# Attention values with probabilities as the stationary operand, query-major

## The diff under test

Probabilities become the stationary operand: a unit's values are one matmul for each 128 queries and each 128 keys, with 130 columns moving (128 values and two columns of ones), and the output has queries on the partitions, the row sum in column 128. Three query blocks of a job share one PSUM bank (two alternate), the fourth is in a single bank, `bank[2]`, which held the row sums before; its matmuls of a job's first unit are issued with the second unit. The addition of the halves, the ones matmul, and ScalarE's Ln and Exp go; VectorE takes reciprocals of the sums and scales. The store to DRAM is token-major, 256-byte pieces. In the output projection each 128-token tile is loaded (512 KB), turned by 16 transposes on TensorE and copied out of PSUM by VectorE in two copies of 128x1024 bf16; the first tile is turned in the last slots of attention. GpSimd writes the ones columns. The buffers move in SBUF; the schedule of side parts is the same.

```diff
-            def values / row_sums (before)
-                    mm = e.matmul(bank[T % 2][:, c:512], vbuf[P % 2][...128 columns...],
-                                  pring[:, p0 + c:p0 + 512], ...)
...
+            def block_values(un, b, first):
+                u, P, T = un["u"], un["P"], un["T"]
+                acc = bank[2][:, 0:VW1] if b == 3 else bank[T % 2][:, b * VW1:(b + 1) * VW1]
+                for half in range(2):
+                    v0 = ((2 * un["m"] + half) * 2 + un["hh"]) * VW1
+                    p0 = (u % PR) * 1024 + half * 512 + b * 128
+                    mm = e.matmul(acc, pring[:, p0:p0 + 128], vbuf[P % 2][:, v0:v0 + VW1],
+                                  start=(first and half == 0), stop=(u == block_last[(T, b)] and half == 1),
+                                  skip_group_check=True)
+                return mm
             def values(un):
...
+                if un["k"] == 1:
+                    if T >= 1:
+                        e.wait_ge(sO3, T)
+                    block_values(units[u - 1], 3, True).then_inc(sPV, 1)
+                e.wait_ge(sExp, u + 1)
+                order = [b for b in range(r, 3 if un["first"] else 4)]
+                if un["diag"]:
+                    order = order[1:] + order[:1]
+                for n, b in enumerate(order):
+                    if un["diag"] and b == r:
+                        e.wait_ge(sMk, mask_no[u])
+                    mm = block_values(un, b, un["first"] and n == 0)
+                if not un["first"]:
+                    mm.then_inc(sPV, 1)
...
+            def turn_half(n, half):
+                k = 2 * n + half
+                if k >= 2 or half:
+                    e.wait_ge(sAcp, k - 1 if n else 1)
+                dst = bank[half if n else 0][:].bitcast(BF16)
+                for j in range(8):
+                    c0 = (half * 8 + j) * 128
+                    mm = e.transpose(dst[:, j * 128:(j + 1) * 128], atm[n % 2][:, c0:c0 + 128], idn_b[:])
+                mm.then_inc(sAtr, 1)
...
-                for un in sum_slots.get(s, []):
-                    row_sums(un)
...
-            e.wait_ge(sO, NJ)
-            e.wait_ge(sLn1, NJ)
+            e.wait_ge(sExp, NU)
...
             def normalise(T):
-                e.wait_ge(sRl, T + 1)
+                A, C, o = bank[T % 2], bank[2], (T % 2) * 4
+                a0 = (T % 4) * 512
+                e.wait_ge(sPV, jobs[T]["last"] + 1)
...
+                e.reciprocal(rs[:, o + 3:o + 4], C[:, VD:VD + 1])
+                e.reciprocal(rs[:, o:o + 3], bass.AP(A, VD, [[512, 128], [VW1, 3]])).then_inc(sRec, 1)
+                e.wait_ge(sRec, T + 1)
+                e.tensor_scalar(out=astage[:, a0 + 384:a0 + 512], in0=C[:, 0:VD], scalar1=rs[:, o + 3:o + 4],
+                                scalar2=None, op0=ALU.mult).then_inc(sO3, 1)
+                e.tensor_tensor(out=by_three(astage, a0), in0=bass.AP(A, 0, [[512, 128], [VW1, 3], [1, VD]]),
+                                in1=bass.AP(rs, o, [[16, 128], [1, 3], [0, VD]]), op=ALU.mult).then_inc(sO, 1)
...
             for s in range(NU + 3):        # VectorE
                 if s < NU:
                     if units[s]["diag"]:
                         diagonal(units[s])
-                    pair_sum(units[s])
+                if s - 2 in job_end:
+                    normalise(job_end[s - 2])
                 for ev in by_slot.get(s - 1, []):
                     evict(ev)
...
-                if s - 3 in job_end:       # ScalarE
-                    inverse(job_end[s - 3])
```

More of the change, by code:

```diff
@@ L103, in side_schedule @@
     return slots, events, by_slot
[L106 to L114, removed]
 def build_program(cfg):
@@ L140, in build_program @@
     PR = 6
+    VW1 = VD + 2
     nc = bass.Bass("TRN2", target_bir_lowering=False)
@@ L159, in build_program @@
     q_sc = nc.dram_tensor("q_sc", [NP, 2, 128, TOK], BF16, kind="Internal")
-    attn_sc = nc.dram_tensor("attn_sc", [H, 128, TOK], BF16, kind="Internal")
+    attn_sc = nc.dram_tensor("attn_sc", [NTL, 128, H * VD], BF16, kind="Internal")
     x2_sc = nc.dram_tensor("x2_sc", [NTH, 128, D], F32, kind="Internal")
@@ L166, in build_program @@
     q_a = q_sc.ap()
-    attn_a = attn_sc.ap()
     with ExitStack() as st:
@@ L184, in build_program @@
         epsb = at("epsb", 1, F32)
+        qm = at("qm", NP * NJB, F32)
+        bnd = at("bnd", NP * NJB, F32)
+        kpm = at("kpm", 16, F32)
+        kab = at("kab", 16, F32)
+        kmx = at("kmx", 4, F32)
+        ksq = at("ksq", 2, BF16)
+        kb2 = at("kb2", 2, F32)
+        rs = at("rs", 16, F32)
         common = place[0]
@@ L196, in build_program @@
         keven = [at("keven0", S, BF16), None]
-        vbuf = [at("vbuf0", NT * 256, BF16), None]
+        vbuf = [at("vbuf0", NT * 2 * VW1, BF16), None]
         qslot = [at("qslot0", 2 * TOK, BF16), None]
[L199 to L205, removed]
         a2_base = place[0]
@@ L249, in build_program @@
         kodd[1] = at("kodd1", S, BF16)
-        vbuf[1] = at("vbuf1", NT * 256, BF16)
+        vbuf[1] = at("vbuf1", NT * 2 * VW1, BF16)
         qslot[1] = at("qslot1", 2 * TOK, BF16)
         pring = at("pring", PR * 1024, BF16)
-        padd = at("padd", PR * 512, BF16)
-        lnl = at("lnl", 2 * 512, F32)
-        rl = at("rl", 2 * 512, F32)
+        spot(163)
         dmask = at("dmask_s", 256, BF16)
@@ L260, in build_program @@
         wo_bf = at("wo_bf", ICC * D, BF16)
-        attn_b = [at("attn_b0", ICC * 512, BF16), at("attn_b1", ICC * 512, BF16)]
+        spot(80)
+        atm = [at("atm0", ICC * 128, BF16), at("atm1", ICC * 128, BF16)]
+        afm = [at("afm0", ICC * 128, BF16), at("afm1", ICC * 128, BF16)]
         x2 = at("x2", NTH * D, F32)
@@ L310, in build_program @@
             sem("sVmm"), sem("sVev"), sem("sBmm"), sem("sB2"), sem("sB3"), sem("sB4"), sem("sBnd"))
-        sS, sExp, sMk, sPV, sPair, sSums = (
-            sem("sS"), sem("sExp"), sem("sMk"), sem("sPV"), sem("sPair"), sem("sSums"))
-        sLn1, sRl, sO = sem("sLn1"), sem("sRl"), sem("sO")
+        sS, sExp, sMk, sPV, sOnes = (sem("sS"), sem("sExp"), sem("sMk"), sem("sPV"), sem("sOnes"))
+        sRec, sO3, sO = sem("sRec"), sem("sO3"), sem("sO")
         sAst = [sem(f"sAst{k}") for k in range(4)]
         sWo, sWoM, sX2 = sem("sWo"), sem("sWoM"), sem("sX2")
-        sAttL = [sem("sAttL0"), sem("sAttL1")]
+        sAtm = [sem("sAtm0"), sem("sAtm1")]
+        sAtr, sAcp = sem("sAtr"), sem("sAcp")
         sXc = [sem(f"sXc{k}") for k in range(NTH)]
@@ L363, in build_program @@
         slots, events, by_slot = side_schedule(units, jobs, NP, NK, NV)
-        sum_slots = sum_schedule(units, jobs)
         job_end = {jb["last"]: jb["T"] for jb in jobs}
+        block_last = {(jb["T"], b): max(un["u"] for un in units if un["T"] == jb["T"] and un["c"] <= 128 * b)
+                      for jb in jobs for b in range(4)}
         pair_last = [max(un["u"] for un in units if un["P"] == P) for P in range(NP)]
@@ L384, in build_program, with by_three @@
                 mask_no[un["u"]] = n_mask
+        def by_three(tile, off):
+            return bass.AP(tile, off, [[tile.shape[1], 128], [128, 3], [1, 128]])
         def two(tile, off, n):
@@ L390, in build_program @@
         tile_of = [12, 13, 14, 15, 8, 9, 10, 11, 0, 1, 2, 3, 4, 5, 6, 7]
+        TURN0 = jobs[NJ - 1]["first"] + 4
         GG = SUPC * NSL
@@ L529, in values @@
             def values(un):
-                u, P, T, c = un["u"], un["P"], un["T"], un["c"]
+                u, P, T = un["u"], un["P"], un["T"]
+                r = un["c"] // 128
                 if u == 0 or pair_last[P - 1] + 1 == u:
                     e.wait_ge(sVev, NV * (P + 1))
+                    e.wait_ge(sOnes, min(P, 1) + 1)
                 if un["first"] and T >= 2:
                     e.wait_ge(sO, T - 1)
-                if un["diag"]:
-                    e.wait_ge(sMk, mask_no[u])
-                else:
-                    e.wait_ge(sExp, u + 1)
@@ L539, in values @@
-                for half in range(2):
[L540 to L553, removed]
+                if un["k"] == 1:
+                    if T >= 1:
+                        e.wait_ge(sO3, T)
+                    block_values(units[u - 1], 3, True).then_inc(sPV, 1)
@@ new lines, in values, with turn @@
+                e.wait_ge(sExp, u + 1)
+                order = [b for b in range(r, 3 if un["first"] else 4)]
+                if un["diag"]:
+                    order = order[1:] + order[:1]
[5 more added lines that the diff above has]
+                    mm.then_inc(sPV, 1)
+            def turn(n):
+                e.wait_ge(sAtm[n % 2], 16 * (n // 2 + 1))
+                for half in range(2):
+                    turn_half(n, half)
@@ L564, in tensor_program @@
                     values(units[s - 1])
-                for un in sum_slots.get(s, []):
-                    row_sums(un)
                 for ev, part in slots.get(s, []):
                     side(ev, part)
```

(81 more changed lines are left out.)

## What the kernel has to compute

```python
scores = jnp.einsum('bhqd,bhkd->bhqk', q_full, k_full) * scale
scores = jnp.where(causal[None, None], scores, jnp.finfo(scores.dtype).min)
probs = jax.nn.softmax(scores, axis=-1)
attn = jnp.einsum('bhqk,bhkd->bhqd', probs, v)
out = jnp.transpose(attn, (0, 2, 1, 3)).reshape(b, s, H * V_DIM)
return out @ Wo          # x + this; then layernorm, silu(gate) * up, down, + x
```

## The kernel as it stood

| what | us |
|---|---|
| three runs | 4361.54, 4379.98, 4704.49; median 4379.98 |
| profiled execution: its own time; span of its slowest core | 4359.79; 4357.9 |
| PE busy, of the span | 4215.2 (97%) |
| DVE, ACT busy | 1814.2 (42%), 1072.6 (25%) |
| ACT exponentials, L986, x640 | 609.9 |
| PE row sums, L552, x640 | 201.3 |
| DVE addition of the two halves, L812, x640 | 240.4 |
| ACT Ln and Exp of the sums, L994 and L996, x64 each | 38.2 and 40.3 |
| granted clock of the eight cores | 0.993 to 0.995 |

### One profiled run, no edit

How to read it: one execution, slowest core, us unless ns; L and a number is a source line. 1 busy time by engine, 2 the same in 40 slices (tenths; PEclk the granted TensorE clock), 3 DMA queues, 4 the chain that set the end, 5 groups by cost and what they waited for, 6 DMA issues and landing times.

```text
span 4357.9 us, 60739 instructions; the slowest of 8 cores (4350.4 to 4357.9 us)
## 1 busy us (share of the span) xinstructions
PE 4215.2 (97%) x20816; PEld 1983.2 (46%) x20816; DVE 1814.2 (42%) x3230; ACT 1072.6 (25%) x1362; POOL 202.6 (5%) x342
## 2 busy tenths in 40 slices
PE   5998999999999999999999999999999999999999
PEld 3444444444444444444444444444444444444444
DVE  4324766666665332332332332342243343233233
ACT  3332128888889422000000000000000000000000
POOL 0001110000000000000000000000000000000000
PEclk9999999999999999999999999999999999999999
DMA  9375210000003745345346336438635535534533
GB/s 216 101 154 130 78 51 21 20 22 22 21 21 72 220 152 93 63 77 98 58 71 97 65 65 96 72 59 201 109 68 98 106 68 92 93 59 75 99 59 97
DMA packets 109893, 374.43 MB, mean 86 GB/s; under 512 B 10656, under 2 KB 55840, under 8 KB 83104
## 3 DMA queue, kind: packets, MB, share of 16 engines
q0 software_dynamic: 43920, 227.82, 32.5%
q1 hardware_dynamic: 58768, 136.43, 9.8%
q10 hardware_dynamic: 6912, 6.29, 0.5%
HBM read 545.88 MB, written 52.43 MB: 137 GB/s over the span
## 4 chain that ended last, share of the span: by engine, by line
PE 89%; DVE 5%; ACT 2%; issue 2%; DMA 1%; DVEq 0%; ACTq 0%; POOL 0%; SPq 0%; POOLq 0%
PE psW L623 20%; PE psW L628 20%; PE bank L643 15%; PE psW L425 6%; PE psW L597 5%; PE stg L643 5%; PE psW L525 4%; PE psW L495 4%; PE bank L542 3%; PE stg L473 2%; ACT pring L986 2%; PE bank L552 2%; DMA xring<-x 1%; PE stg L464 1%; DVE kab L732 1%
## 5 line engine op out<-in xcount | busy, mean ns | idle before, releaser
L623 PE MATMUL psW<-xn,wgu 128*128 128x512 bf16 x4096 | 925.8, 379 | 2.9 <-ACT xn L1014 1.7
L628 PE MATMUL psW<-xn,wgu 128*128 128x512 bf16 x4096 | 925.8, 379 | 0.0
L877 DVE TENSOR_TENSOR gated<-silu,psW 128x512 bf16<-128x512 f32 x256 | 176.1, 688 | 1576.0 <-PE psW L628 1566.5
L1026 ACT ACTIVATE silu<-psW 128x512 f32<-128x512 f32 x256 | 152.9, 597 | 2461.1 <-PE psW L623 2461.0
L643 PE MATMUL bank<-wd_bf,gated 128*128 128x512 bf16 x3072 | 704.8, 379 | 0.0
L986 ACT ACTIVATE pring<-psW,bnd 128x1024 bf16<-128x1024 f32 (+3 forms) x640 | 609.9, 983 | 135.7 <-PE psW L525 87.6
L623 PEld LDWEIGHTS psW<-xn,wgu 128*128 128x128 bf16 x4096 | 400.5, 98 | 486.4 <-issue 3.5
L628 PEld LDWEIGHTS psW<-xn,wgu 128*128 128x128 bf16 x4096 | 400.9, 98 | 483.2
L901 DVE TENSOR_TENSOR x<-bank,x 128x512 f32<-128x512 f32 x744 | 513.1, 692 | 129.0 <-DVE x L901 108.6
L643 PEld LDWEIGHTS bank<-wd_bf,gated 128*128 128x128 bf16 x3072 | 300.6, 98 | 362.4
L542 PE MATMUL bank<-pring,vbuf 128*128 128x512 bf16 (+3 forms) x1280 | 340.7, 348 | 0.0
(11 more groups left out here) (112 smaller groups left out, 2464.2 us busy)
## 6 DMA issues: line engine op xcount, KB each, us to landing
wgu<-wgu POOLq DMA_DIRECT2D x128, 1024.0 KB, 33.2
wd_bf<-wdT POOLq DMA_DIRECT2D x128, 512.0 KB, 12.2
xring<-x SPq DMA_DIRECT2D x32, 1024.0 KB, 9.9
x<-x SPq DMA_DIRECT2D x16, 1024.0 KB, 10.5
y<-x SPq DMA_DIRECT2D x15, 1024.0 KB, 12.3
attn_sc<-astage SPq DMA_DIRECT2D x64, 128.0 KB, 1.8
wo_bf<-wo POOLq DMA_DIRECT2D x16, 512.0 KB, 14.9
x_sc<-x SPq DMA_DIRECT2D x8, 1024.0 KB, 5.1
```

Of the source, the lines that this page charges most:

```text
L623: mm = e.matmul(psW[:, s * 512:(s + 1) * 512], wgu[k % 8][:, dcx * 128:(dcx + 1) * 128], xn2[:, dcx * TH + s * 512: dcx * TH + (s + 1) * 512],
L628: mm = e.matmul(psW[:, (2 + s) * 512:(3 + s) * 512], wgu[k % 8][:, D + dcx * 128: D + (dcx + 1) * 128], xn2[:, dcx * TH + s * 512: dcx * T ...
```

## Timing with the edit

The kernel now needs 0.85% less time.

| | before | after |
|---|---|---|
| undisturbed runs, us | 4358.4 to 4380.0 | 4324.1, 4324.1, 4325.1 |
| ratio of these, 95% interval | | 0.9915 [0.9894, 0.9937] |
| span of core 5, us | 4355.3 | 4315.6 |
| attention: first exponential to first Wo matmul, core 5 | 624.0 to 1450.8: 826.8 | 621.2 to 1392.6: 771.4 |
| output projection: first to last Wo matmul, core 5 | 237.1 | 255.6 |

The change makes the kernel 0.85% faster, some 37 us. The median of all seven runs after it, 4554.64 us, is higher only because in four of them one die or both ran at a lower granted clock, the profiled one among them (cores 0 to 3 at 0.94, cores 4 to 7 at 0.99); so core 5 is read here, on the undisturbed die.

The account below looks back on a forecast made before the run. Attention was taken as TensorE-bound (busy 766.5 of 827 us): 102 us of stream and 25 us of eviction waits off, 15 us of stalls on, 112 us shorter. Output projection adds 17 us: net 95 us off, 4275 us, range 4225 to 4340 us.

Parts of the forecast that it names:

- TensorE's stream falls by about 102 us: Attention: removing row sums saves 116 us, values as 130-column matmuls cost 245 us against 232 us, leaving 623 us of stream.
- The rival that had short matmuls at 75 ns and a wait of 1.5 us a job for the single bank of the fourth block: Attention values and 64 jobs: 83 and 96 us come back, kernel about 4455 us; chance of slower 0.04.
- Eviction waits mostly go, 25 us: Attention: VectorE loses 240 us of additions and no longer holds evictions behind an exponential, so some 25 us of waits go.
- ScalarE and TensorE stall each other for 15 us: Attention: a full exponential takes 1.113 us, a full unit's TensorE work averages 1.13 us; stalling in turns adds 15 us.
- Output projection plus 17 us: Output projection: 240 transposes at 55 ns add 13 us on TensorE; with handovers and loads, 17 us.

## Afterwards

### Why the prediction was wrong

The kernel became 37 us faster, ratio 0.9915 [0.9894, 0.9937], where 95 us were forecast, 4275 us in a range of 4225 to 4340 us. The direction was right, and the undisturbed runs (4324 us) lie in the range, which was wider than the forecast gain; the size was off by more than half, mostly because of one step. In what follows, side parts are the pieces of the next head pair's K and V projection that TensorE does between units of attention, and an eviction is VectorE's emptying of the PSUM bank that they fill.

**TensorE's stream falls by about 102 us: held.** Row sums of 116 us went. Eight value matmuls of 130 columns, each with its own weight load, start 0.46 us before what follows, 57 to 58 ns each against 56 ns forecast. With the row sums left out of the old kernel and nothing put in their place, attention took 753 us against 771 us with the whole change, so query-major values cost 18 us, 13 us forecast; the stream fell by about 98 us. The rival that had short matmuls at 75 ns and a wait of 1.5 us a job for the single bank of the fourth block did not happen: 57 to 58 ns, and TensorE's waits of the stage have none for that bank.

**Eviction waits mostly go, 25 us: this step failed, and it is the main cause.** They rose from 47 to 71 us, a difference of 48 us to the forecast in a stage that came out 57 us too long (55 us gained, 112 us forecast). The prediction argued that VectorE would evict sooner without its additions. But it had evicted as soon already: the first copy of a K eviction began on average 0.55 us after the start of the last K matmul in the old kernel and 0.50 us in the new one, which over the 56 of them is 3 us and not 25. One K eviction is 2.1 us of VectorE instructions on one PSUM bank, which the next K event needs again, and row sums were part of what TensorE did meanwhile. Three full slots with such an event took 4.45 us before and 4.26 us after, though three row sums of 0.22 us had gone: only the sum between the two parts of the projection stood in the loop of projection and eviction, and the other two had kept TensorE busy while VectorE evicted. TensorE's own work in these slots is 4.10 us before and 3.52 us after, which is what they took with short evictions, so the eviction held them back by 0.35 us before and by 0.74 us after. In the new kernel they still took 4.26 us with ScalarE's exponentials cut short, and 3.55 us with one of the three eviction instructions moved behind the release of the bank.

With the evictions cut to a sixteenth of their columns, a head pair with side parts fell from 98.9 to 88.0 us in the new kernel and from 105.1 to 97.0 us in the old one. With that cut in both kernels the change gained 72 us in attention instead of 55 us; these 17 us and the 25 us that the prediction added make 42 of the 57 missing us. That the K waits come from removing the sums and not from the new matmuls is shown by the old kernel without its sums: 41.7 us at the K bank, 40.9 us in the new kernel, 26.6 us in the old. The waits for V evictions did not rise in that run (15.3 us; 15.5 us in the old kernel, 22.9 us in the new one); what raised them was not taken apart.

**ScalarE and TensorE stall each other for 15 us: right in direction, too small, and argued from averages.** TensorE's waits for the exponential rose from 7 to 18 us, but with the evictions cut in both kernels the 72 us gained are still 15 us short of the 87 us that stream and this charge alone would give. The prediction set ScalarE's 1.113 us for a full exponential beside 1.13 us of TensorE work averaged over units. Exponentials in a row start only 1.01 us apart, though (two in 2.12 us), and TensorE's work in a full slot without a side part went from 1.08 us, five passes of 0.215 us, to about 0.89 us. In the last head pair, which has no side parts, 28 of the 79 distances between exponentials were 1.07 or 1.08 us and 33 were 1.01 to 1.05 us before; 59 are 1.00 or 1.01 us now. So where TensorE had set the pace 0.07 us of a row sum's 0.22 us came back, and where ScalarE had, nearly nothing; the rest came around the ends of jobs, where ScalarE's Ln and Exp of the sums went too. This pair gained 7.8 us of about 12 us of stream and stands at 76.5 us over 75 us of exponentials; with exponentials cut short it fell to 68.8 us. In pairs with side parts the same cut gave 1.4 us, and 3.1 us once the evictions were short.

**Output projection plus 17 us: held.** It took 255.6 us instead of 237.1 us, 18.5 us more.

The sum for attention: 98 us of stream off, 23 us of eviction waits and 10 us of exponential waits on, leaves 65 us; 55 us were measured. The last 10 us (TensorE filling again after more waits would be one candidate) were not taken apart.

### What to carry to other kernels

Before work is taken off the bound engine, ask what each piece of it covers: where another engine empties a single buffer meanwhile, the piece is worth nothing once the work between one filling and the next is shorter than the emptying (here two of three row sums a K event). Price it by kind of slot, not by the stage's average, since each kind may end on another engine. And shortening the visible wait by moving instructions later on the same in-order engine gives back only what no other consumer behind them needs (moving the K maximum behind the release of its bank was to give 38 us and gave 8 us).

### What the runs showed of the hardware

VectorE copied 128x1024 bf16 out of PSUM in 0.68 us (32 copies, 0.672 to 0.692 us), no longer than 128x512 float32 (0.69 us). The Trainium skill, "VectorE: DVE Perf Modes", section "Why PSUM operands drop a tier", caps an operand in PSUM at twice the base rate for 16-bit data and at the base rate for float32; the two durations agree.

A maximum over 64 partitions by 512 bf16 from SBUF took 0.68 us, as long as over 128 partitions by 512 float32 from PSUM (0.69 us): the narrower type, half of the partitions and SBUF as the source did not make it faster together.

A weight load row of 97 ns (the mean of 4352 loads) is no price per matmul: 130-column matmuls, each with its own load, still streamed at 57 to 58 ns.

Exponentials of 128x1024 whose rows are 1.11 us long started 1.01 us apart when they followed each other, two in 2.12 us: the length of a row is more than its pace.
